# Expert blocks of 256 rows with four buffers of weights and rows, zero fills beside the block table, and third-stage constants made in the expert stage

## What was changed

Blocks have 256 rows instead of 512, and there are 152 of them (a multiple of four) instead of 80. Weights and rows come into four buffers, so block n+4 loads where block n was; everything else stays in pairs. A block's weights are still the whole set of its expert (578 KB). On the queue of loads the store of block n now comes before the loads of block n+4. The experts' counts are passed on before the table is made, and the zero fills (9, each of 256 rows now) start from them; the wait for the table comes after the fills. The third stage's weights are loaded before the fills, and its constants are made on VectorE and TensorE before the first block.

```diff
-BLK = 512
+BLK = 256
+BR = 4
     blocks = (2 * tokens + E * (BLK - 1)) // BLK
-    blocks += blocks % 2
+    blocks += -blocks % BR
...
-        w_blk = pair("w_blk", [128, WCOLS], F32, mem_b)
-        rows_in, rows_out = pair("rows_in", [128, CB, D], F32, mem_b), pair("rows_out", [128, CB, D], F32, mem_b)
+        w_blk = [sb(f"w_blk{q}", [128, WCOLS], F32, mem_b) for q in range(BR)]
+        rows_in = [sb(f"rows_in{q}", [128, CB, D], F32, mem_b) for q in range(BR)]
+        rows_out = pair("rows_out", [128, CB, D], F32, mem_b)
...
-        TB = [P[s][0][:, 0, :] for s in range(2)]
-        HB = [[P[s][0][:, 1, :], P[s][1][:, 0, :]] for s in range(2)]
-        YB = [P[s][1][:, 1, :] for s in range(2)]
+        TB = [P[s][0][:, 0, 0:BLK] for s in range(2)]
+        HB = [[P[s][0][:, 1, 0:BLK], P[s][1][:, 0, 0:BLK]] for s in range(2)]
+        YB = [P[s][1][:, 1, 0:BLK] for s in range(2)]
...
+                self.n, self.q, self.s, self.k = BR * i + q, q, q % 2, (BR // 2) * i + q // 2
...
         def b_sync(sp):
-            sp.wait_ge(table_ready, 1)
+            for dst, src in ((w_qkv, "w_qkv"), (w_att, "w_att"), (w_g, "w_g")):
+                sp.dma_start(dst[:], a[src]).then_inc(loaded_c, 16)
+            sp.wait_ge(tails_ready, 1)
...
             sp.wait_ge(zero_filled, 16 * (E + 1))
+            sp.wait_ge(table_ready, 1)
             for s in range(2):
                 sp.wait_ge(scattered[s], 16 * 2 * NG * ITERS)
...
+            def load(b):
+                if not first(b.i):
+                    hold(sp, in_turned[b.s], b.k - BR // 2 + 1)
...
+                if not first(b.i):
+                    hold(sp, rows_out_ready[b.s], b.k - BR // 2 + 1)
...
+            with sp.Fori(1, GROUPS) as i:
+                for q in range(BR):
+                    store(Block(i - 1, q))
+                    load(Block(i, q))
...
+            def hidden(b, c):
+                if c == 0:
+                    pe.wait_ge(w_landed[b.q], 16 * b.i + 16)
+                    pe.wait_ge(xt_ready[b.s], b.k + 1)
                 if c >= 2:
+                    pe.wait_ge(hid_ready[b.s], FC * b.k + c - 1)
+                nc.tensor.matmul(HB[b.s][c % 2], w_blk[b.q][:, c * 128:(c + 1) * 128], x_t[b.s][:], start=True, stop=True
+                                 ).then_inc(hid_done[b.s], 1)
...
+            pe.wait_ge(loaded_c, 16 * 3)
+            nc.tensor.matmul(TB[1][:, 0:1], w_att[:], V("v_b"), start=True, stop=True).then_inc(bias_done, 1)
             pe.wait_ge(table_ready, 1)
+            pe.wait_ge(c_ready, 1)
...
+            v.tensor_copy(tails[:], count[0:1, :]).then_inc(tails_ready, 1)
...
+            v.wait_ge(bias_done, 1)
+            v.tensor_tensor(att_bias[:], TB[1][:, 0:1], V("attn_b"), ALU.add).then_inc(c_ready, 1)
+            v.tensor_copy(band[:], C("band"))
+            v.tensor_copy(ident_h[:], C("ident"))
+            v.tensor_reduce(parity[:], C("head_rows").rearrange("p (t j) -> p j t", j=2), AX_X, ALU.add)
+            v.memset(ones_k[:], 1.0)
+            v.tensor_scalar(q_neg[:], V("q_b"), -float(HD) ** -0.5, None, ALU.mult).then_inc(c_ready, 1)
...
         def c_vector(v):
-            v.wait_ge(loaded_c, 16 * 3)
-            v.tensor_copy(band[:], C("band"))
-            v.tensor_copy(ident_h[:], C("ident"))
-            v.tensor_reduce(parity[:], C("head_rows").rearrange("p (t j) -> p j t", j=2), AX_X, ALU.add)
-            v.memset(ones_k[:], 1.0)
-            v.tensor_scalar(q_neg[:], V("q_b"), -float(HD) ** -0.5, None, ALU.mult).then_inc(c_ready, 1)
-            v.wait_ge(c_ready, 1)
-            v.wait_ge(bias_done, 1)
-            v.tensor_tensor(att_bias[:], A1[:, 1, 0:1], V("attn_b"), ALU.add).then_inc(c_ready, 1)
-            v.wait_ge(c_ready, 2)
             v.wait_ge(out_rows_step, 1)
```

More of the change, by code:

```diff
@@ L202, in build @@
         tails = sb("tails", [1, E], I32)
+        w_qkv, w_att, w_g = sb("w_qkv", [128, 3 * D]), sb("w_att", [128, D]), sb("w_g", [128, E2])
+        q_neg, att_bias = sb("q_neg", [128, 1]), sb("att_bias", [128, 1])
+        band, ident_h = sb("band", [128, cw["band"][1]], BF16), sb("ident_h", [128, 128], BF16)
+        parity, ones_k = sb("parity", [128, 2]), sb("ones_k", [KW, 2 * HD])
+        place = [sb(f"place{s}", [G, 2 * NG], I32) for s in range(2)]
         loaded = sem("loaded")
@@ L1037, in build @@
         count_done, table_step, table_ready = sem("count_done"), sem("table_step"), sem("table_ready")
-        out_rows_step, zero_filled = sem("out_rows_step"), sem("zero_filled")
-        w_landed, r_landed, block_stored = sems("w_landed"), sems("r_landed"), sems("block_stored")
+        out_rows_step, zero_filled, tails_ready = sem("out_rows_step"), sem("zero_filled"), sem("tails_ready")
+        w_landed = [sem(f"w_landed{q}") for q in range(BR)]
+        r_landed = [sem(f"r_landed{q}") for q in range(BR)]
+        block_stored = sems("block_stored")
+        loaded_c, c_ready, bias_done = sem("loaded_c"), sem("c_ready"), sem("bias_done")
         in_turned, xt_ready, hid_done, hid_ready = (sems("in_turned"), sems("xt_ready"), sems("hid_done"),
@@ L1042, in build, with __init__, first, following @@
         y_done, rows_out_ready = sems("y_done"), sems("rows_out_ready")
-        TB = [P[s][0][:, 0, :] for s in range(2)]
-        HB = [[P[s][0][:, 1, :], P[s][1][:, 0, :]] for s in range(2)]
-        YB = [P[s][1][:, 1, :] for s in range(2)]
+        TB = [P[s][0][:, 0, 0:BLK] for s in range(2)]
+        HB = [[P[s][0][:, 1, 0:BLK], P[s][1][:, 0, 0:BLK]] for s in range(2)]
+        YB = [P[s][1][:, 1, 0:BLK] for s in range(2)]
+        GROUPS = NB // BR
+        class Block:
+            def __init__(self, i, q):
+                self.n, self.q, self.s, self.k = BR * i + q, q, q % 2, (BR // 2) * i + q // 2
+                self.i = i
+            def first(self):
+                return first(self.k)
+        def following(b):
+            return Block(b.i, b.q + 1) if b.q + 1 < BR else Block(b.i + 1, 0)
         def b_sync(sp):
-            sp.wait_ge(table_ready, 1)
+            for dst, src in ((w_qkv, "w_qkv"), (w_att, "w_att"), (w_g, "w_g")):
+                sp.dma_start(dst[:], a[src]).then_inc(loaded_c, 16)
+            sp.wait_ge(tails_ready, 1)
             for e in range(E + 1):
@@ L1059, in b_sync @@
             sp.wait_ge(zero_filled, 16 * (E + 1))
+            sp.wait_ge(table_ready, 1)
             for s in range(2):
                 sp.wait_ge(scattered[s], 16 * 2 * NG * ITERS)
[L1063 to L1067, removed]
-                             expert_in[bass.DynSlice(r, BLK), :].rearrange("(p c) d -> p (c d)", c=CB)
[L1069 to L1085, removed]
@@ L1086, in b_sync @@
-            for s in range(2):
-                store(NB - 2 + s, s, NB // 2 - 1)
+            def load(b):
+                if not first(b.i):
+                    hold(sp, in_turned[b.s], b.k - BR // 2 + 1)
+                r = sp.value_load(table[0:1, bass.DynSlice(b.n, 1)], min_val=0, max_val=E * REGION)
+                sp.dma_start(rows_in[b.q][:].rearrange("p c d -> p (c d)"),
+                             expert_in[bass.DynSlice(r, BLK), :].rearrange("(p c) d -> p (c d)", c=CB)
+                             ).then_inc(r_landed[b.q], 16)
+                if not first(b.i):
+                    hold(sp, rows_out_ready[b.s], b.k - BR // 2 + 1)
+                e = sp.value_load(table[0:1, bass.DynSlice(NB + b.n, 1)], min_val=0, max_val=E - 1)
+                sp.dma_start(w_blk[b.q][:], a["w_exp"][bass.DynSlice(e * 128, 128), :]).then_inc(w_landed[b.q], 16)
@@ new lines, in store @@
+            def store(b):
+                hold(sp, rows_out_ready[b.s], b.k + 1)
+                sp.dma_start(expert_out[bass.DynSlice(b.n * BLK, BLK), :].rearrange("(p c) d -> p (c d)", c=CB),
+                             rows_out[b.s][:].rearrange("p c d -> p (c d)")).then_inc(block_stored[b.s], 16)
+            for q in range(BR):
+                load(Block(0, q))
+            with sp.Fori(1, GROUPS) as i:
+                for q in range(BR):
+                    store(Block(i - 1, q))
+                    load(Block(i, q))
@@ L1088, in b_sync @@
+            for q in range(BR):
+                store(Block(GROUPS - 1, q))
             for s in range(2):
@@ L1095, in b_tensor, with turn_in, outputs @@
             nc.tensor.matmul(YB[0][:, 0:E], C("ones")[0:G, :], chosen[:], start=True, stop=True).then_inc(count_done, 1)
-            def turn_in(s, k):
-                pe.wait_ge(r_landed[s], 16 * k + 16)
+            def turn_in(b):
+                pe.wait_ge(r_landed[b.q], 16 * b.i + 16)
                 for c in range(CB):
-                    last = nc.tensor.transpose(TB[s][:, c * 128:(c + 1) * 128], rows_in[s][:, c, :], C("ident"))
-                last.then_inc(in_turned[s], 1)
-            def hidden(s, k, c):
+                    last = nc.tensor.transpose(TB[b.s][:, c * 128:(c + 1) * 128], rows_in[b.q][:, c, :], C("ident"))
+                last.then_inc(in_turned[b.s], 1)
```

(83 more changed lines are left out.)

## The computation

```python
topv, topi = jax.lax.top_k(logits, K)          # K = 2 of E = 8
probs = jax.nn.softmax(topv, axis=-1)
w = jnp.sum(jax.nn.one_hot(topi, E, dtype=x.dtype) * probs[..., None], axis=-2)
h = jax.nn.gelu(jnp.einsum('bsd,edf->ebsf', x, e_w1) + e_b1[:, None, None, :])   # d = 128, f = 512
ye = jnp.einsum('ebsf,efd->ebsd', h, e_w2) + e_b2[:, None, None, :]
moe = jnp.einsum('ebsd,bse->bsd', ye, w)
```

## The kernel as it stood

| what | value |
|---|---|
| median of 3 runs | 3230.64 us (3222.39 to 3238.7) |
| the profiled execution | 3227.45 us, its span 3225.6 us |
| TensorE busy over the span | 2856.0 us, 89% |
| VectorE, ScalarE, GpSimd busy | 2032.0, 1798.4, 1287.8 us |
| first product of the expert stage, by the chain of waits | at 1251.38 us |
| last addition of the bias, by the timeline | at 1864.08 us, 0.69 us long |
| TensorE busy, 1300 to 1700 us | 400 of 400 us, granted clock 1.00 |
| blocks in that stretch (w_blk loads issued) | 53, so 7.6 us each |
| transfers in that stretch | 146 GB/s, DMA engines 49% busy |
| last scatter issued by GpSimd | at 1238.33 us |
| last zero fill landed, by the chain of waits | 1242.41 + 2.35 = 1244.8 us |

### Its profile

How to read it: one execution, slowest core, us unless ns; L and a number is a source line. 1 busy time by engine, 2 the same in 40 slices (tenths; PEclk the granted TensorE clock), 3 DMA queues, 4 the chain that set the end, 5 groups by cost and what they waited for, 6 DMA issues and landing times.

```text
span 3225.6 us, 77673 instructions
## 1 busy us (share of the span) xinstructions
PE 2856.0 (89%) x28351; PEld 2073.9 (64%) x28351; DVE 2032.0 (63%) x4335; ACT 1798.4 (56%) x3405; POOL 1287.8 (40%) x1252
## 2 busy tenths in 40 slices
PE   6999998999899975999999948988988998888897
PEld 4666666666666654676766636666666666666665
DVE  4888888888888873111111116777777777777776
ACT  4777776777677762333333316555555555555554
POOL 1365556655665561000000055444444444444430
PEclk9999999999999987999999969999999999999998
DMA  3122222222222113454444511111111111111110
GB/s 123 66 98 83 76 73 96 81 78 73 90 86 80 51 35 120 142 152 141 149 144 147 148 52 36 46 44 43 43 44 43 43 43 44 43 43 43 43 32 26
DMA packets 108465, 245.23 MB, mean 76 GB/s; under 512 B 21984, under 2 KB 39264, under 8 KB 104288
## 3 DMA queue, kind: packets, MB, share of 16 engines
q1 hardware_dynamic: 83808, 206.37, 20.0%
q0 software_dynamic: 24576, 37.80, 4.4%
HBM read 173.56 MB, written 70.52 MB: 76 GB/s over the span
## 4 chain that ended last, share of the span: by engine, by line
PE 52%; DVE 24%; issue 12%; ACT 6%; another core or an unknown queue 2%; POOL 2%; DMA 1%; DVEq 1%; SPq 1%; ACTq 0%; POOLq 0%
PE psum L1109 9%; PE psum L1120 9%; PE psum L477 9%; PE psum L1475 3%; PE psum L1450 3%; PE psum L1467 3%; PE psum L1492 3%; DVE c L1914 2%; DVE acc L769 2%; PE psum L1514 2%; PE psum L1502 2%; PE psum L512 2%; PE psum L1524 2%; DVE unit L780 1%
## 5 line engine op out<-in xcount | busy, mean ns | idle before, releaser
L1400 POOL DMA_INDIRECT ycho<-expert_out,place x384 | 359.3, 936 | 718.0 <-DVE place L1778 634.5
L1007 POOL DMA_INDIRECT expert_in<-rows,slot_i x384 | 444.5, 1157 | 132.2 <-issue 110.9
L1150 ACT ACTIVATE hid<-psum,w_blk 128x512 f32<-128x512 f32 x320 | 219.9, 687 | 420.4 <-PE psum L1109 420.4
L1695 ACT ACTIVATE ex<-psum,smin 128x96 f32<-128x96 f32 x1152 | 296.5, 342 | 193.0 <-DVE smin L1785 192.8
L1421 POOL TENSOR_TENSOR qdiag<-qs,parity 128x128 f32<-128x128 f32 x288 | 114.3, 402 | 545.2 <-PE psum L1492 308.6
L477 PE MATMUL psum<-xn,w_in 128*128 128x288 f32 x1024 | 302.0, 419 | 32.6 <-ACT rf L691 21.2
L1109 PE MATMUL psum<-x_t,w_blk 128*128 128x512 f32 x640 | 304.8, 609 | 2.0 <-DMA w_blk<-w_exp_in 2.0
L1120 PE MATMUL psum<-w_blk,hid 128*128 128x128 f32 x2560 | 299.2, 275 | 0.1
L1120 PEld LDWEIGHTS psum<-w_blk,hid 128*128 128x128 f32 x2560 | 292.3, 192 | 0.8 <-issue 0.5
L983 POOL TENSOR_TENSOR unit<-unit 128x576 f32<-128x576 f32 x64 | 132.9, 2076 | 377.4 <-ACT unit L644 261.0
L1492 PE MATMUL psum<-keys,qdiag 32*32 32x96 f32 x9216 | 266.8, 245 | 6.4 <-issue 6.1
(11 more groups left out here) (236 smaller groups left out, 6082.0 us busy)
## 6 DMA issues: line engine op xcount, KB each, us to landing
xin<-x_in SPq DMA_DIRECT2D x32, 1716.0 KB
w_blk<-w_exp_in SPq DMA_DIRECT2D x80, 578.0 KB, 4.2
rows_in<-expert_in SPq DMA_DIRECT2D x80, 256.0 KB, 3.3
expert_out<-rows_out SPq DMA_DIRECT2D x80, 256.0 KB, 4.2
h_dram<-h SPq DMA_DIRECT2D x32, 288.0 KB
x_dram<-x SPq DMA_DIRECT2D x32, 288.0 KB
h1c<-h_dram SPq DMA_DIRECT2D x32, 288.0 KB
x2c<-x_dram SPq DMA_DIRECT2D x32, 288.0 KB
```

The source lines that it names most:

```text
L1007: pool.indirect_dma_start(out=expert_in[:, :], out_offset=bass.IndirectOffsetOnAxis(ap=slot_i[z.s][:, n:n + 1], axis=0), in_=rows[z.s][:, ...
L1150: nc.scalar.activation(hid[s][:, c, :], HB[s][c % 2], ACT.Gelu_apprx_tanh, bias=w_blk[s][:, FF + FC * D + c:FF + FC * D + c + 1]).then_inc ...
L1400: pool.indirect_dma_start(out=ycho[x.s][:, k, :], out_offset=None, in_=expert_out[:, :], in_offset=bass.IndirectOffsetOnAxis(ap=place[x.s] ...
L1695: done = nc.scalar.activation(ex[u % RING][:, b, :], score_bank(u)[:, b * KW:(b + 1) * KW], ACT.Exp, bias=smin[u % RING][:, b:b + 1], scal ...
```

## Forecast, written ahead of the run

The prediction took TensorE to be the limit in the expert stage. Its terms, +23 us for the stage and -3 and -6.5 us for two gaps, summed to +13 us: 3243 us, between 3212 and 3282.

## Measured

New time over old: 1.0021, so close to no change.

| | before | after |
|---|---|---|
| median of 36 runs | 3230.19 us | 3235.73 us |
| range | 3222.39 to 3238.7 | 3229.69 to 3246.74 |
| the profiled execution, its span | 3227.45, 3225.6 us | 3236.86, 3234.9 us |

The ratio of after to before is 1.0021, with a 95% interval of 1.0015 to 1.0028: the changed kernel is slower by 0.2%, about 5.5 us by the medians.

A forecast was written before the change was run, and what follows sets the result against it.

The forecast's parts named there:

- within 0.5%: Whole kernel: the changed time lies within 0.5% of the time before; chance 0.35.
- slower by more than 0.5%: Whole kernel: the changed kernel takes over 0.5% longer than before; chance 0.43.
- The block: Expert stage, 256 rows: first layer about 2.15 us, transposes 0.22, second layer 1.79; given as 4.15 us.
- The estimate of ScalarE's time for 256 columns: Expert stage, first layer: 0.69 us less 256 columns at 0.83 ns, an estimated 0.47 us.
- halving the block halves the columns but not the handshake: Expert stage: TensorE's third product still waits for ScalarE to empty its bank, starting at 1.26 us instead of 0.85.
- The stage: Expert stage: 152 blocks of 4.15 us are 631 us against 80 x 7.6 = 608, so 23 us more.
- The two gaps: Before the expert stage, first loads wait less for zero fills, 3 us; after it, gathers start about 6.5 us sooner.
- The transfers: Expert stage: 834 KB in 4.15 us, 200 GB/s against 146, expected to keep up with three blocks of lead.
- The other side: Expert stage: handshake costs nothing extra, block 3.8 us, stage 578, kernel about 3191 us; faster by over 0.5% had 0.22.

## Looking back

### Why the prediction was right: the bank hand-over takes back what the smaller blocks save

The prediction was 3243 us, a little slower, with 3212 to 3282 as its range and slower as its likeliest case; 3235.73 us was measured, 5.5 us above before. That is slower beyond its interval, but by 0.2%, so it falls in the case "within 0.5%", which had a chance of 0.35. The case with the most, slower by more than 0.5% with 0.43, did not happen, and the forecast itself, 0.4% above before, did not lie in it either. The terms below show why 13 us came out smaller: the stage gave 6 us less than forecast, the gaps came as forecast, and the first and third stages, which had no term, are 1.9 us longer, so that the two profiled executions are 9.3 us apart. The rest, from 9.3 to 5.5 us, lies within the spread of single runs.

**The main cause.** Of a block's four first-layer products the third writes the PSUM bank of the first, and TensorE waits until ScalarE has emptied it. With 256 columns the third product starts 1.27 us after the first, though the columns of the first two take about 0.86 us: 0.40 us lost in each of 152 blocks. With 512 columns it was 0.18 us in each of 80. When each of the four products got a bank of its own and nothing else was changed, the block fell from 4.135 to 3.73 us (from the first bias addition to the last, over 151 blocks), the stage from 630.4 to 569.9 us and the kernel from 3235.7 to 3173.2 us. With 512-row blocks (and the gaps already shortened) the same four banks took the stage from 613.3 to 598.6 us. So the wait costs the changed kernel 60.5 us of its stage where it cost 14.7, and these 45.8 us more outweigh the 28.7 us that the fewer rows save: that is the stage's +17 us. The two shorter gaps then give 9.6 us back. Without the wait the small blocks are a clear gain, 1.8% under the kernel before.

**The block, forecast 4.15 us.** Measured 4.135. The terms of the forecast (2.15 us first layer, 0.22 transposes, 1.79 second layer) add up to 4.16 and were measured as 2.13, 0.22 and 1.79. The estimate of ScalarE's time for 256 columns, 0.47 us from the slope between other sizes, was right: 475 ns. The step that carried the forecast, "halving the block halves the columns but not the handshake", held.

**The stage, forecast +23 us.** Measured +17.0. This term was mis-sized by three small things. The block of before was rounded to 7.6 us and is 7.633 (from the first bias addition to the last, 79 blocks), 2.6 us over 80 blocks. The new block is 0.015 us shorter than forecast, 2.3 us over 152. The stage's start and drain beyond the blocks are 1.9 us instead of 2.8. Per 256 rows the block went from 3.82 to 4.135 us, 48.4 us in 152 blocks, and eight blocks fewer of 3.82 us gave 30.5 back.

**The two gaps, forecast -3 and -6.5 us.** These are the times from the last slots of the first stage to the first product, which waited for the zero fills, and from the last bias addition to the first gather, which waited for the third stage's constants. Measured -3.4 and -6.3. With only the early fills and constants, and blocks, buffers and queue order as before, the first gap was 24.9 us instead of 28.5 and the second 3.2 instead of 9.1, and the kernel took 0.9949 (0.9927 to 0.997) of the time before. The first load now goes 3.1 us after the last scatter was issued instead of 7.2, so it is held by that scatter and no longer by the zero fills, as forecast. That the size fits so well is partly luck. The last scatter was taken to stay where it was, but it is issued 17.0 us after the last slots instead of 15.5 (why, no run shows), and the load is only 2.6 us earlier. The other 0.8 us comes between the first load and the first product, 5.1 us instead of 5.9, with a row transfer half as large; the forecast had no term for it.

**The transfers, forecast to keep up at 200 GB/s.** They did: 207 GB/s at 66% of the DMA engines, and no wait of TensorE for a transfer in the middle of the stage. With half of each block's weight bytes left out the rate was 135 GB/s and the kernel took 3237.5 us, the same within its interval. With a bank for each product the rate rose to 229 GB/s, still without a wait. What the prediction did not say is how much hangs on the four buffers. With two, 256-row blocks took 6.4 us each and the kernel 3583.5 us (one run), with most of the waiting for rows; even 512-row blocks with two buffers took 9.3 us each and the kernel 3345.8 us, because the store now stands ahead of the row load in the queue. Back in the old order they took 7.6 us.

**The other side.** The strongest way to a faster kernel was that a block of 256 rows costs half of one of 512, 3.8 us, with no more handshake per row than before: 3191 us. It did not happen. Without the 45.8 us that the handshake costs more than before, the changed kernel would be at an estimated 3190 us, so its price was right. The 3173 us measured with four banks are a step beyond it, since there the 14.7 us of the kernel before are gone too.

### What to carry to other kernels

When a block is halved, list what in it is a round trip between engines and not work: it stays whole and is paid twice as often, and the shorter work beside it hides less of it. With two banks in turn the producer loses what one product, the consumer and the two hand-overs take beyond the columns of two products. At 256 columns that is 0.43 + 0.475 + 0.37 - 0.86 = 0.41 us (measured 0.40), at 512 columns 0.86 + 0.69 + 0.37 - 1.73 = 0.19 (measured 0.18). Four banks, free here because the second layer of the block before has already waited until ScalarE read the other pair, remove it; three were not run.

In a queue of transfers, a load placed behind a store inherits the store's wait. With four buffers no wait for a transfer showed in the stage; with two it cost 1.6 us in each 512-row block.

### What the runs showed of the hardware

The hand-over between TensorE and ScalarE has two parts in these traces. ScalarE starts 0.21 us after the columns of a product are through (0.64 us after the start of a product of 0.43 us). TensorE's next product starts about 0.16 us after ScalarE is done, 0.05 us to the weight load and 0.11 us of loading. Together they are the 0.37 us above. The Trainium skill, "TensorE: Matmul & The Clock Gate", section "Single matmul latency", gives a bf16 product at full clock about 166 ns beyond its columns; the 0.21 us seen here, of f32 products and with ScalarE's own start in it, do not contradict that; no run here separates the two.

The fixed part of a Gelu is 263 ns (475 ns at 256 columns, 687 at 512), and 424 ns against 691 on VectorE's additions from PSUM is a fixed 157 ns. The shorter piece costs ScalarE more busy time, 275.9 us against 219.9 over the stage, though five per cent fewer columns are computed. ScalarE's total did not set the time in any of these kernels (at most 189 of 400 us busy), but the fixed 263 ns of a single Gelu stand in the hand-over: they are the larger part of what the round trip has beyond its columns, 263 of some 630 ns, beside 210 and 160.

The weights, 578 KB a block, landed 3.7 us after issue while the DMA engines were 66% busy, and 3.9 us at 74%; with the larger row transfers of the 512-row blocks it was 4.2 us at 49% and also at 38%. Behind a store, the row load whose address comes from the table was issued 1.27 to 1.50 us later and the weight load another 1.27 to 1.30 us later (in the runs with the store first), with only some 0.35 us of each the issue itself. From a weight load to the next store it was at least 0.6 us in the kernel before. By these rows a store, the two loads and a third such load would take an estimated 0.6 + 3 x 1.27 = 4.4 us, more than the 3.73 us of a block with four banks.
